# Moving attention's weight preparation into the feed-forward stage, splitting batch 0's first load, and keeping a quarter of the expert weights on chip

**Profile.** One profiled execution on the slowest core, in us unless ns is written; L12 is line 12 of the kernel. 1 busy time (PEld: TensorE's weight loads), 2 busy tenths in 40 slices (PEclk: granted clock), 3 DMA queues, 4 the chain that ended last, 5 costly groups with the idle time before them and its releaser, 6 DMA issues. The chain is left out here.

```text
span 2939.6 us, 38781 instructions
## 1 busy us (share of the span) xinstructions
PE 2358.2 (80%) x10792; PEld 1127.5 (38%) x10792; DVE 1763.1 (60%) x3696; ACT 1176.8 (40%) x1618; POOL 1240.5 (42%) x1737
## 2 busy tenths in 40 slices
PE   5999975888888369999999999999885675489882
PEld 4766654344444112222222222222223443255551
DVE  7999997666665666666666666666632344144441
ACT  5323513444434115555555555555562111133230
POOL 3777760344343112333333333333212777455552
PEclk9999997999999669999999999999997677699996
DMA  6433507970000166555555555555511652599997
GB/s 243 131 106 116 166 23 261 311 262 0 0 0 0 47 98 99 104 105 104 109 105 107 102 102 102 106 103 102 95 35 56 250 207 96 147 278 284 274 265 151
DMA packets 255873, 385.84 MB, mean 131 GB/s; under 512 B 36707, under 2 KB 144739, under 8 KB 253712
## 3 DMA queue, kind: packets, MB, share of 16 engines
q1 hardware_dynamic: 205520, 276.78, 37.6%
q0 software_dynamic: 50240, 107.80, 14.7%
HBM read 215.49 MB, written 202.10 MB: 142 GB/s over the span
## 5 line engine op out<-in xcount | busy, mean ns | idle before, releaser
L1234 DVE TENSOR_REDUCE att_mx<-att_pm 128x1 f32<-128x512 f32 x1024 | 641.8, 684 | 410.8 <-PE att_pm L1430 404.5
L1349 ACT ACTIVATE att_pT<-att_pex 128x1024 f32<-128x1024 f32 x512 | 525.1, 1028 | 466.9 <-PE att_pex L1464 466.7
L1430 PE MATMUL att_pm<-att_ks,att_qs 96*128 96x512 bf16 x1024 | 404.8, 396 | 80.3 <-DVE att_mx L1234 39.9
L1464 PE MATMUL att_pex<-att_qs,att_ks 99*128 99x512 bf16 x1024 | 386.9, 385 | 4.6 <-DMA att_qs<-att_mrow 2.8
L448 PE MATMUL ssm_y<-arena 128*128 128x288 f32 x1280 | 325.9, 413 | 37.6 <-POOL arena L390 16.8
L1263 POOL TENSOR_TENSOR att_pad<-att_zero 128x1 f32<-128x1 f32 x112 | 21.4, 191 | 674.1 <-ACT att_on L1322 556.2
L1430 PEld LDWEIGHTS att_pm<-att_ks,att_qs 96*128 96x128 bf16 x1024 | 99.6, 97 | 493.5 <-DVE att_mx L1234 417.0
L448 PEld LDWEIGHTS ssm_y<-arena 128*128 128x128 f32 x1280 | 241.4, 192 | 121.8 <-POOL arena L390 21.3
L1447 PE MATMUL att_pav<-att_pT,att_va 128*32 128x512 f32 x2048 | 272.2, 608 | 15.7 <-ACT att_on L1322 13.9
L1560 POOL DMA_INDIRECT slot_rows<-route_xr,route_target x192 | 186.9, 974 | 96.2 <-issue 56.8
L865 ACT ACTIVATE ffn_th<-ffn_pg,ffn_cc 128x512 f32<-128x512 f32 x128 | 88.0, 687 | 246.1 <-PE ffn_pv L917 246.1
(11 more groups left out here) (249 smaller groups left out, 3830.8 us busy)
## 6 DMA issues: line engine op xcount, KB each, us to landing
slot_rows<-ffn_blank SPq DMA_DIRECT2D x8, 4616.0 KB, 43.1
moe_xg<-slot_rows SPq DMA_DIRECT2D x64, 577.0 KB, 11.1
qk_parts<-att_prt SPq DMA_DIRECT2D x64, 384.0 KB, 2.5
att_qs<-qk_parts SPq DMA_DIRECT2D x192, 128.0 KB, 4.6
att_ks<-qk_parts SPq DMA_DIRECT2D x192, 128.0 KB, 7.7
ssm_wf<-in_L_ffn_w_gv SPq DMA_DIRECT2D x16, 1024.0 KB, 6.8
weighted<-att_on POOLq DMA_DIRECT2D x64, 256.0 KB, 4.8
moe_wu<-in_L_ffn_w_up SPq DMA_DIRECT2D x64, 256.0 KB, 6.7
```

The costliest lines, as they stand in the source:

```text
L1234: nc.vector.tensor_reduce(mx[:, c:c + 1], pm[c % 2][:, :], AX.X, ALU.max).then_inc(S["mx_out"], 1)
L1349: nc.scalar.activation(pT[:, u % 2, h, :, :], pex[h % 2][:, :, :], ACT.Exp, scale=SCALE).then_inc(S["ex_out"], 1)
L1430: nc.tensor.matmul(pm[c % 2][:, :], qs[0:KS, s, j, q * P:(q + 1) * P], ks[0:KS, s, j, :], start=True, stop=True).then_inc(S["mx_mm"], 1)
L1464: mm = nc.tensor.matmul(pex[h % 2][:, k, :], ks[0:KS + PARTS, s, GH * (u // 2) + h, key * P:(key + 1) * P], qs[0:KS + PARTS, s, GH * (u // ...
```

**Timings so far.**

| what | us |
|---|---|
| median of the runs | 2945.09 |
| profiled execution / its span | 2941.27 / 2939.6 |
| TensorE / VectorE busy (share of the span) | 2358.2 (80%) / 1763.1 (60%) |
| a feed-forward tile near the end (third up products of the last two tiles at 926.17 and 939.49) | 13.3 |
| VectorE: moments of four tiles (L639), their aggregation (L644), the copy (L647), from 961.16 to 964.37 | 3.2 |
| finish of the norm, 990.72 to 992.52 | 1.8 |
| weight transposes (L1008), 16 of them / feed-forward's closing transposes and product at 950.71 and 953.82 | 3.8 / 1.89 and 5.28 |
| an expert, where nothing is late (up product at 2654.58 and 2659.86) | 5.28 |
| DMA share and rate, 2649 to 2720 | 1.10, 283 GB/s |

**Computes.**

```python
x = x + ssm_attention(ctx, ctx, layernorm(x))                 # layer 0, x is 16 x 256 x 512
x = x + bit_ffn(layernorm(x))                                 # 512 -> 2 x 2048 -> 512, quantised
x = x + softmax_attention(layernorm(x), ctx, ctx)             # layer 1, 16 heads of 16 features
    # q = Wq xT + bq, k = Wk ctxT + bk, v = Wv ctxT + bv;  out = Wo softmax(q k / 16) v + bo
x = x + moe(layernorm(x))                                     # 64 experts, top 6, capacity 256 rows
    # per expert: h = silu(x w_up[:, :64]) * (x w_up[:, 64:]);  y = h w_down
```

**Patch.** The four weights and biases are loaded at the start of the feed-forward stage; the weights are turned behind its last up product, and the moments of X are taken tile by tile, two tiles late. Batch 0 of the attention makes q0, k0, q1, k1 (before: q0, q1, k0, k1), and loads the first eight heads before the last eight are stored. Weights of experts 0, 4, 8, ... are loaded during `route` and stay on chip. The buffer for the turned weights serves earlier stages as scratch.

```diff
 def bit_ffn(...):
+            for i, n in enumerate(("Wq", "Wk", "Wv", "Wo")):
+                sp.dma_start(raw[:, i, :, :], a["L1_xattn_" + n].rearrange("(t p) f -> p t f", p=P)).then_inc(raw_in, 16)
...
+            def stats(n):
+                dve.wait_ge(S["x_done"], n + 2)
+                norm.tile_stats(dve, n, n)
             def body(n, s):
...
                 maximum(n, s, 1)
+                if type(n) is not int or n >= 2:
+                    stats(n - 2)
                 product(n, s, 2)
...
             back(NT - 2, 0)
+            stats(NT - 2)
             back(NT - 1, 1)
+            stats(NT - 1)
+            norm.finish_vector(dve)
+            dve.wait_ge(pb_done, 1)
+            nc.vector.tensor_tensor(bo[:, :], bo[:, :], pb, ALU.add).then_inc(bo_done, 1)
...
             loop(act, body)
+            for i in range(4):
+                act.wait_ge(turn_done, i + 1)
+                nc.scalar.copy(WT[:, i, :, :], pw[i]).then_inc(turned, 1)
             h_out(NT - 1, 1)
+            norm.finish_scalar(act)
...
             loop(pe, body)
+            pe.wait_ge(raw_in, 64)
+            for i in range(4):
+                pe.wait_ge(S["vg_free"], 2 + 4 * NT - 1 + i % 2)
+                for k in range(CT):
+                    for o in range(CT):
+                        ins = nc.tensor.transpose(pw[i][:, k, o * P:(o + 1) * P], raw[:, i, o, k * P:(k + 1) * P], ident[:, :])
+                ins.then_inc(turn_done, 1)
             h_in(NT - 1, 1)
...
-def attention_weights(nc, a, norm, ident, WqT, WkT, WvT, WoT, bq, bk, bo):
...
 def softmax_attention(...):
-    PIECES = ("q0", "Q0", "q1", "Q1", "k0", "K0", "k1", "K1")
+    PIECES = ("q0", "Q0", "k0", "K0", "q1", "Q1", "k1", "K1")
...
+    def place(b, kind, j):
+        key = int(kind in "kK")
+        return 2 * j + key if paired(b) else 2 * key + j
...
             context(0)
-            for i in range(4):
-                store(0, i, i + 1, 16 * (i + 1))
-            load(0, 0)
-            load(0, 1)
+            for half in range(2):
+                for i in (2 * half, 2 * half + 1):
+                    store(0, i, i + 1, 16 * (i + 1), paired=True)
+                load(0, half)
...
 def route(...):
+            for i in range(KEPT):
+                sp.dma_start(wu0[:, i, :, :], a["L1_ffn_w_up"][KEEP * i].rearrange("(k p) h -> p k h", p=P)).then_inc(S["kept"], 16)
+                sp.dma_start(wd0[:, i, :], a["L1_ffn_w_down"][KEEP * i]).then_inc(S["kept"], 16)
             for n in range(NT):
                 sp.wait_ge(S["x_done"], n + 1)
...
 def experts(...):
+        def up_w(e):
+            return wu[:, e % KEEP - 1, :, :] if e % KEEP else wu0[:, e // KEEP, :, :]
...
-                sp.dma_start(wu[:, s, :, :], wup[e].rearrange("(k p) h -> p k h", p=P)).then_inc(w_loaded[s], 16)
-                sp.dma_start(wd[:, s, :], wdown[e]).then_inc(w_loaded[s], 16)
+                if s > 0:
+                    sp.dma_start(wu[:, s - 1, :, :], wup[e].rearrange("(k p) h -> p k h", p=P)).then_inc(w_loaded[s - 1], 16)
+                    sp.dma_start(wd[:, s - 1, :], wdown[e]).then_inc(w_loaded[s - 1], 16)
```

More of the change, by code:

```diff
@@ L273, with ssm_attention @@
 WC = W1C + W2C
-def ssm_attention(nc, kpad, qT, cT, arena, gv, wo, tern, sums_out, scales):
+def ssm_attention(nc, kpad, qT, cT, arena, gv, wo, tern, sums_out, scales, scratch):
     NB4 = LT * B
@@ L284, in ssm_attention @@
         spill = st.sb("spill", [P, 2, B, WRAPPED])
-        wf, wqf = st.sb("wf", [P, 2, 4, L]), st.sb("wqf", [P, 4 * L])
-        wq, wide = wqf[:, :].bitcast(BF16).rearrange("p (s i d) -> p s i d", s=2, i=4), wqf[:, 0:WC * P]
+        wf, wqf = st.sb("wf", [P, 2, 4, L]), scratch[:, :, :, :].rearrange("p i k o -> p (i k o)")
+        wq, wide = wqf.bitcast(BF16).rearrange("p (s i d) -> p s i d", s=2, i=4), wqf[:, 0:WC * P]
         sums, tot, rs = st.sb("sums", [P, WC]), st.sb("tot", [P, 2]), st.sb("rs", [P, 2])
@@ L528, in _, with transpose_out @@
             add(H0 - 1, LT - 1)
-def transpose_out(nc, x, qT, X, ident, identb, tern, w1T, w2T, norm):
+def transpose_out(nc, x, qT, X, ident, identb, tern, w1T, w2T, scratch, norm):
     XS = 4
@@ L536, in transpose_out @@
         norm = norm(st)
-        xin, wq = st.sb("xin", [P, XS, CT, L]), st.sb("wq", [P, 2, 4, L], BF16)
+        xin = st.sb("xin", [P, XS, CT, L])
+        wq = scratch[:, :, :, :].rearrange("p i k o -> p (i k o)").bitcast(BF16).rearrange("p (s i d) -> p s i d", s=2, i=4)
         pt = [st.ps(f"pt{i}", [P, L]) for i in range(2 * CT)]
@@ L683, in next_id, with bit_ffn @@
     return next(_ids)
-def bit_ffn(nc, X, mean, rstd, residual, norm_w, w1T, s1, w2T, s2, identb, rows, side):
+def bit_ffn(nc, a, X, mean, rstd, residual, w1T, s1, w2T, s2, ident, identb, rows, side, WT, biases):
+    norm_w = a["L0_ffn_norm_w"]
+    bq, bk, bo = biases
     HT = F2 // P
@@ L707, in bit_ffn @@
         blank, blank_made, blanked = st.sb("blank", [P, ROW]), st.sem("blank_made"), st.sem("blanked")
+        raw, bv = st.sb("raw", [P, 4, CT, C]), st.sb("bv", [P, CT])
+        raw_in, b_in, turn_done, turned, pb_done, bo_done = (st.sem(n) for n in "raw_in b_in turn_done turned pb_done bo_done".split())
+        norm = Norm(nc, st, X, mean, rstd)
+        pw = [p[:, :].rearrange("p (k o) -> p k o", k=CT) for p in (*pg, *pv)]
+        pb = px[:, 0, 0:2 * CT].bitcast(F32)
         block = st.block()
@@ L722, in _ @@
             sp.dma_start(g[:, :], norm_w.rearrange("(a n) -> a n", a=1).broadcast_to([P, L])).then_inc(S["g_loaded"], 16)
+            for i, n in enumerate(("Wq", "Wk", "Wv", "Wo")):
+                sp.dma_start(raw[:, i, :, :], a["L1_xattn_" + n].rearrange("(t p) f -> p t f", p=P)).then_inc(raw_in, 16)
+            for t, n in ((bq, "bq"), (bk, "bk"), (bo, "bo"), (bv, "bv")):
+                for j in range(CT):
+                    sp.dma_start(t[:, j:j + 1], a["L1_xattn_" + n][j * P:(j + 1) * P].rearrange("(p a) -> p a", a=1)).then_inc(b_in, 16)
             sp.wait_ge(blank_made, 2)
@@ L729, in _ @@
             sp.wait_ge(blanked, 16 * 9)
+            sp.wait_ge(b_in, 16 * 4 * CT)
         @block.vector
@@ L811, in _ @@
             back(NT - 2, 0)
+            stats(NT - 2)
             back(NT - 1, 1)
+            stats(NT - 1)
+            norm.finish_vector(dve)
+            dve.wait_ge(pb_done, 1)
+            nc.vector.tensor_tensor(bo[:, :], bo[:, :], pb, ALU.add).then_inc(bo_done, 1)
+            dve.wait_ge(bo_done, 1)
         @block.gpsimd
@@ L968, in _ @@
                 down(NT - 1, 1, half)
+            pe.wait_ge(turned, 4)
+            pe.wait_ge(b_in, 16 * 4 * CT)
+            for o in range(CT):
+                for k in range(CT):
+                    ins = nc.tensor.matmul(pb[:, o:o + 1], WT[:, 3, k, o * P:(o + 1) * P], bv[:, k:k + 1], start=(k == 0), stop=(k == CT - 1))
+            ins.then_inc(pb_done, 1)
 H1 = 16
@@ L1063, in batch_of, with paired @@
         return BATCH.get(t, BATCH.get(t[0]))
+    def paired(b):
+        return type(b) is int and b == 0
+    def place(b, kind, j):
+        key = int(kind in "kK")
+        return 2 * j + key if paired(b) else 2 * key + j
     with Stage(nc, "att") as st:
@@ L1146, in context, with store @@
                 sp.dma_start(cx[:, :, :], ctx[bass.ds(b, 1), :, :].rearrange("a (t p) l -> p (a t) l", p=P)).then_inc(S["cx_loaded"], 16)
-            def store(s, i, ready, done):
-                w, t = i // 2, i % 2
+            def store(s, i, ready, done, paired=False):
+                t, w = (i // 2, i % 2) if paired else (i % 2, i // 2)
                 sp.wait_ge(S["split"], ready)
-                sp.dma_start(scr[s, w, :, t * P:(t + 1) * P, :].rearrange("r p l -> p r l"), prt[:, t, :, :]).then_inc(S["stored"], 16)
+                sp.dma_start(scr[s, w, :, t * P:(t + 1) * P, :].rearrange("r p l -> p r l"), prt[:, i % 2, :, :]).then_inc(S["stored"], 16)
                 sp.wait_ge(S["stored"], done)
@@ L1211, in task @@
                 if kind == "n":
-                    wait(dve, S["qk_mm"], 4 * b - 2)
+                    wait(dve, S["qk_mm"], 3 if type(b) is int and b == 1 else 4 * b - 2)
                     wait(dve, S["scaled"], b - 3)
@@ L1303, in task @@
                     return
-                i = 2 * (kind == "K") + j
-                hi, mid, lo = (prt[:, j, part, :] for part in range(PARTS))
+                i = place(b, kind, j)
+                hi, mid, lo = (prt[:, i % 2, part, :] for part in range(PARTS))
                 pool.wait_ge(S["qk_out"], 2 * (4 * b + i + 1))
@@ L1335, in task @@
                     return
-                i = 2 * (kind == "K") + j
-                bias = (bq, bk)[i // 2][:, j:j + 1]
+                i = place(b, kind, j)
+                bias = (bq, bk)[kind == "K"][:, j:j + 1]
                 act.wait_ge(S["qk_mm"], 4 * b + i + 1)
@@ L1341, in task @@
                 nc.scalar.activation(qf[:, :], pmisc[:, :], ACT.Identity, bias=bias).then_inc(S["qk_out"], 1)
```

(47 more changed lines are left out.)

**Effect.** Faster: a run takes 1.7% less time than it did.

The kernel after takes 2895.39 us (median of 4 runs, 2894.02 to 2896.75), the kernel before, measured beside it, 2944.45 us (2943.26 to 2953.09): ratio 0.9827, 95% interval 0.9808 to 0.9846. The profiled execution has a span of 2892.3 us, 47.3 us less than the one before.

A forecast was written before the change was run, and what follows sets the result against it. The kernel was taken as a row of stages, gaining where one unit waits alone, with TensorE setting feed-forward's period and DMA full in the experts: 2945 - 34 - 2 + 1 - 9 - 9 = 2892 us, range 2880 to 2908.

The forecast's parts named there:

- The moments, 34 us: Feed-forward to attention boundary: 38.2 us, mostly VectorE taking moments of 32 tiles, shrinks to 4.4 us, about 34 us gone.
- The moments in the body, 1 us: Feed-forward body: moments, about 1.2 us of VectorE per tile, fit where it idled 1.53 us; 1 us charged in all.
- A warmer clock in the last tile, 2 us: Last feed-forward tile: 16 transposes fill a TensorE gap of about 3.7 us; a warmer clock may return 2 us.
- The start of attention, 9 us: Attention's start: with key 0 second, first loads start after two stores, about 10 us earlier; 9 us taken.
- The experts, 9 us: 64 experts: 347.6 us would be 337.6 at the undisturbed 5.27 us period; fewer weight loads gain 9 us.
- DMA, which was full, left below TensorE's chain by a quarter fewer weight bytes: Experts: DMA is full; dropping 96 of about 1,473 KB per expert should leave it below TensorE's chain, 9 us.
- The moved 6 MB cost nothing: Route stage: the moved weight loads fall into its quiet start and cost nothing.

**Why the prediction was right, and which of its terms were not.**

The prediction was 2892 us with a range of 2880 to 2908; 2895.39 us were measured. The main cause is the boundary between feed-forward and attention: from the last gated product to attention's first instruction it took 54.2 us before and 20.0 after, and with this part of the change alone the kernel took 2901.81 us against 2946.13 (35 to 50 us faster). In that kernel's profile 35.9 us of the gain stand at the boundary; most of the rest lies in attention and the experts (4.3 us each), whose code was that of before, so the 44 us between the medians are not all the boundary's own.

- **The moments, 34 us.** Right. The forecast left 4.4 us between the last write of X and attention; the trace shows 4.3, before 38.2. With the moments put back behind the last tile, the stretch from the last gated product to attention was 48.7 us: they are 28.7 of the 34.2 us, and the weights with their stage 5.5.
- **The moments in the body, 1 us.** Right. They stand where VectorE waited for ScalarE, and the feed-forward's products take 431.0 us with them, 430.6 before the change and with the moments moved back out; in four other kernels with the moments in the body it was 430.0 to 431.5. About 29 us of VectorE's work, for which every engine waited, became 32 times 1.2 us in a place where VectorE waited itself.
- **A warmer clock in the last tile, 2 us.** Wrong as a fixed term: it gave 0.3. The forecast let the weights' transposes fill TensorE's gap, so that the last transposes and the product behind them would run at the higher clock. The transposes did, and fell from 1.89 to 1.07 us (granted clock 0.50 before, 1.00 after); the product took 5.31 us, before 5.28, because the clock stood at 0.50 in its first 3.3 us. TensorE had been idle for 1.5 us ahead of the transposes and 1.6 ahead of the product. From the last gated product to X's last write it was 16.0 us before and 15.7 after, and 15.6 to 15.7 in four other kernels with the same code there. With the boundary's part of the change alone the clock stayed at 1.00, behind idle times as long, the product took about 3.4 us and the stretch 14.0. The Trainium skill ("TensorE: Matmul & The Clock Gate", What's actually happening) says that the array's clock follows how busy the engine has lately been; the rows agree in kind, but filling the one gap kept the level through the last product in one of six profiles.
- **The start of attention, 9 us.** Right: 10.5 us by the trace (41.9 to 31.4 from attention's first instruction to the first score matmul). With batch 0's four stores back ahead of both loads it was 43.4 us, the kernel took 2903.97 us, 8.6 more, and the remainder of attention was the same to 0.1 us, so that nothing was paid back.
- **The experts, 9 us.** The mechanism was right and the size was that of one execution. The step that failed took 347.6 us of one trace as the experts' fixed time. With all weights loaded in that stage, the stalls between down products were 7.3 us in the trace before, but 1.9 and 2.9 us in two kernels with the same code for it (341.0 and 342.2 us from the first up product to the last down product, before 346.5); with a quarter of the weights kept, all four traces with the kept weights loaded early show no stall and 338.9 to 339.0 us. So keeping them was worth 2 to 8 us by the traces. Undoing this part alone in the changed kernel left 2895.04 us, no slower; doing it alone in the kernel before gave 2940.49 us (12 runs) against 2946.13 (17 runs), 2 to 11 us less, which a few runs would not resolve.
- **DMA, which was full, left below TensorE's chain by a quarter fewer weight bytes.** The stalls went, as forecast, but DMA's busy share hardly fell: 1.07 between 2540 and 2820 us after, 1.09 before between 2580 and 2860 (263 and 276 GB/s). What fell is the time from issue to landing: a gather of rows landed 6.4 us behind its issue (median), before 11.1, a w_down load 7.9 us, before 12.2. The Trainium skill ("DMA: Bandwidth & Descriptors", Issuing engines are not separate DMA queues) says that transfers issued by SyncE and GpSimd run on the same 16 engines; the rows agree: GpSimd's additions to DRAM, which the change leaves alone, landed 6.6 and 7.0 us behind their issue with fewer loads from SyncE, before 7.3.
- **The moved 6 MB cost nothing.** Right, though the trace after seemed to say otherwise: route's first group, from its first instruction to its first scatter, took 32.2 us, before 28.7. Of these 3.5 us, 3.4 are two groups of TensorE's products, in the middle of which the granted clock stood at 0.50. The group took 28.3 us in a run with the same early loads and 34.4 in one with none, where TensorE stood at 0.50 of its clock with idle DMA engines. Issued later, beside the scatters, the loads cost about 3 us: 258.6 us from the first scatter to the last, 255.8 with the loads ahead.

So the parts aimed at gave 52.3 us in the trace, against a forecast of 53 in all, and the two profiled executions differ by only 47.3 us (the medians by 49) because 5.0 us came back elsewhere. That the sum lies within 4 us is partly luck: the clock and the experts gave less than forecast, attention's start gave more, and stretches that no term covered moved by 4.4 us (the start), 3.5 us (route's first group) and -3.4 us (the rest of attention). Of the 4.4 us, 3.7 are there at the end of the kernel's first stage, some 70 us in, whose code the change leaves as it was. The start up to the feed-forward's first gated product took 513.0 and 513.4 us in the two kernels without the boundary's change and 513.8 to 517.8 in the six with it, so that a small cost of the change there is not ruled out.

What stays open: attention from the first score matmul to route took 1200.6 to 1207.5 us in the three profiles in which the moments stood ahead of it in one row, and 1197.1 to 1198.5 us in the five others. Whether the long idle time of TensorE ahead of attention does that was not tried. Nor is it known why the experts stalled for 7.3 us in the kernel before and for 1.9 and 2.9 us in the two others that load all weights there: chance and the place of the buffers were not told apart.

**What to carry to other kernels.**

Look at a stage's edges for work of one engine that everything waits for, and for a place inside the neighbouring stage where the same engine waits for another: here work moved from the first to the second was gained whole (28.7 us, for at most 1 us in the feed-forward stage), and the idle time just ahead of one instruction told that it fitted. A load that waits for all its producers can start after those whose data it needs. Before a stall seen in one trace is priced, look for it in a second execution: here the same code lost 7.3, 1.9 and 2.9 us.

**What the runs showed of the hardware that was not expected.**

- A DMA share over 1 did not tell whether a stage waits for DMA: at 1.09 there were stalls, at 1.07 none. The time from issue to landing separated the two kinds clearly: for the gathers 10.8 to 11.1 us (medians) in the three traces with stalls, 6.4 to 6.6 in the five without.
- Identical work differed between profiles by more than some of the changes: route's first group took 28.3 to 34.5 us, by how long TensorE's granted clock stood at 0.50 while its first products ran, and the kernel's start, whose work is all but unchanged, 513.0 to 517.8 us.
